# Edge sums in the two column halves of the array, one-hot laid out node by node

### Which function is being tuned?

```python
h = jnp.maximum(_layernorm(x), 0.0)
# first layer: mean of the edge features for each destination node, a linear map, softplus
sums = segment_sum(edge_feats, idx_dst, num_segments=n_nodes)
counts = segment_sum(ones, idx_dst, num_segments=n_nodes)
mean_edge = sums / maximum(counts, 1.0)[:, None]
out = concatenate([h, mean_edge, global_feats[batch]], axis=1)
x = x + softplus(out @ W.T) - log(2)
h = jnp.maximum(_layernorm(x), 0.0)
# second layer: attention over the edges, softmax for each destination node
scores = sum(q[dst] * k[src], axis=1) / sqrt(d)
exp = exp(clip(scores - max_per_dst[dst], -50, 50))
alpha = exp / (segment_sum(exp, dst)[dst] + 1e-9)
x = x + relu(segment_sum(v[src] * alpha[:, None], dst) @ Wp.T + bp + h)
```

### Which lines change?

The one-hot of a group is laid out with the node outside and the tile j inside (it was tile outside, node inside), 64 nodes wide, of which the last 8 are zeros that GpSimd writes once. The sum over j so reads contiguous elements, and the stationary operand of a matmul has a stride of 13 elements. Even tiles are multiplied into PSUM partitions 0 to 63 (the left column half of the array), odd ones into 64 to 127 (the right half). ScalarE copies all 128 partitions, and in place of the transpose a matmul with a fold matrix (two identities one above the other) turns the sums and adds the halves.

```diff
--- before.py
+++ after.py
@@ -141,7 +141,7 @@
 
 
         work = sb("work", [P, 4 * J * P])
-        onehot32 = work[:, 0:RING * J * W].rearrange("p (s j n) -> p s j n", j=J, n=W)
+        onehot32 = work[:, 0:RING * J * WS].rearrange("p (s n j) -> p s n j", j=J, n=WS)
 
 
         rowsT = work[:, 0:J * P].rearrange("p (j e) -> p j e", e=P)
@@ -150,7 +150,8 @@
             for i in range(4))
         onehot = sb("onehot", [P, 2, J, W])
         hot_sum = sb("hot_sum", [P, RING, W], BF16)
-        window_sums = sb("window_sums", [W, 2, P])
+        window_sums = sb("window_sums", [P, 2, P])
+        fold = sb("fold", [P, W])
         tile_top = sb("tile_top", [P, W])
         group_top = sb("group_top", [W, 1])
         drop = sb("drop", [P, W])
@@ -224,6 +225,8 @@
         edges_loaded = [sem(f"edges_loaded{i}") for i in range(RING)]
         const_made = sem("const_made")
         zeroed = sem("zeroed")
+        fold_made = sem("fold_made")
+        margin_cleared = sem("margin_cleared")
         weight_turned = sem("weight_turned")
         weight_copied = sem("weight_copied")
         prep = sem("prep")
@@ -437,6 +440,7 @@
             pool.wait_ge(const_made, 4)
             pool.affine_select(out=ident[:, :], in_=ident[:, :], compare_op=ALU.not_equal, fill=1.0, base=0,
                                pattern=[[-1, P]], channel_multiplier=1).then_inc(const_made, 1)
+            pool.memset(onehot32[:, :, W:WS, :].rearrange("p s n j -> p s (n j)"), 0.0).then_inc(margin_cleared, 1)
             pool.memset(sums_norms[:, :, :], 0.0).then_inc(zeroed, 1)
 
 
@@ -552,8 +556,9 @@
 
                 wait_if(pe, sums_copied, n - lag + 1)
                 for j in range(J):
-                    mm = pe.matmul(pB[0:W, slot, 0:P], onehot32[:, edge_slot, j, :], rows[:, edge_slot, j, :],
-                                   start=(j == 0), stop=(j == J - 1))
+                    half = j % 2 * WS
+                    mm = pe.matmul(pB[half:half + WS, slot, 0:P], onehot32[:, edge_slot, :, j],
+                                   rows[:, edge_slot, j, :], start=(j < 2), stop=(j >= J - 2))
                 mm.then_inc(sums_ready, 1)
 
             def turn_sums(slot, hot_slot, n, lag):
@@ -562,7 +567,8 @@
 
                 wait_if(pe, sums_added, n - lag + 1)
                 pe.matmul(pA[:, slot, W:2 * W], ones16[:, :], hot_sum[:, hot_slot, :], start=True, stop=True)
-                pe.transpose(pA[:, slot, 0:W], window_sums[:, slot, :], ident[0:W, 0:W]).then_inc(sums_turned, 1)
+                pe.matmul(pA[:, slot, 0:W], window_sums[:, slot, :], fold[:, :], start=True, stop=True) \
+                    .then_inc(sums_turned, 1)
 
 
             def turn_h1(p):
@@ -591,6 +597,8 @@
 
 
             pe.wait_ge(weight_copied, 7)
+            pe.wait_ge(margin_cleared, 1)
+            pe.wait_ge(fold_made, 1)
             edge_round(0, first=True)
             with pe.Fori(1, NODE_START) as k:
                 edge_round(k)
@@ -787,7 +795,7 @@
                 act.wait_ge(sums_ready, n + 1)
 
                 wait_if(act, sums_turned, n - lag + 1)
-                act.activation(window_sums[:, slot, :], pB[0:W, slot, 0:P], ACT.Copy).then_inc(sums_copied, 1)
+                act.activation(window_sums[:, slot, :], pB[:, slot, 0:P], ACT.Copy).then_inc(sums_copied, 1)
 
 
             def tile_sums(c):
@@ -1062,6 +1070,7 @@
             dve.wait_ge(weight_turned, 3)
             dve.tensor_copy(Wvp[:, :], pB[:, 0, 0:P]).then_inc(weight_copied, 1)
             dve.tensor_copy(global_part[:, :], pB[:, 0, P:P + 1]).then_inc(weight_copied, 1)
+            dve.tensor_tensor(fold[:, :], ident[:, 0:W], ident[:, WS:WS + W], ALU.add).then_inc(fold_made, 1)
             dve.wait_ge(prep, 11)
             dve.wait_ge(zeroed, 1)
 
@@ -1070,16 +1079,16 @@
 
 
                 wait_if(dve, sums_ready, used)
-                shape = [P, J, W]
-                dve.tensor_tensor(onehot32[:, slot], window_iota[:, :].unsqueeze(1).to_broadcast(shape),
-                                  cols.unsqueeze(2).to_broadcast(shape), ALU.is_equal).then_inc(onehot_ready, 1)
+                shape = [P, W, J]
+                dve.tensor_tensor(onehot32[:, slot, 0:W, :], window_iota[:, :].unsqueeze(2).to_broadcast(shape),
+                                  cols.unsqueeze(1).to_broadcast(shape), ALU.is_equal).then_inc(onehot_ready, 1)
 
             def sum_onehot(slot, n, used):
                 dve.wait_ge(onehot_ready, n + 1)
 
                 wait_if(dve, sums_turned, used)
                 with nc.allow_low_precision(reason="counts of at most 13"):
-                    dve.tensor_reduce(hot_sum[:, slot, :], onehot32[:, slot].rearrange("p j n -> p n j"), AX.X,
+                    dve.tensor_reduce(hot_sum[:, slot, :], onehot32[:, slot, 0:W, :], AX.X,
                                       ALU.add).then_inc(hot_summed, 1)
 
             def add_sums(slot, base, n):
```

### Where does the old version spend its time?

One profiled execution on the slowest core, in us unless ns is written; L12 is line 12 of the kernel. 1 busy time (PEld: TensorE's weight loads), 2 busy tenths in 40 slices (PEclk: granted clock), 3 DMA queues, 4 the chain that ended last, 5 costly groups with the idle time before them and its releaser, 6 DMA issues.

```text
span 2775.3 us, 40106 instructions
## 1 busy us (share of the span) xinstructions
PE 2336.7 (84%) x12275; PEld 2205.1 (79%) x12276; DVE 1434.3 (52%) x2294; ACT 631.6 (23%) x1445; POOL 1612.0 (58%) x1675
## 2 busy tenths in 40 slices
PE   2899999754888888888888888888888888888885
PEld 2788888632888888888888888888888888888885
DVE  3666666583444445444544444454445444444443
ACT  1511111262222222222222222222222222222221
POOL 1000000264777777777777777777777777777732
PEclk7999999875555555555555555555555555555555
DMA  7566666311222222222222222222222222222213
GB/s 151 199 232 224 221 227 222 112 32 45 53 53 53 53 53 53 53 52 53 52 53 53 53 53 53 53 52 53 52 53 53 53 52 53 52 53 52 53 34 83
DMA packets 129309, 226.65 MB, mean 82 GB/s; under 512 B 61856, under 2 KB 87621, under 8 KB 129285
## 3 DMA queue, kind: packets, MB, share of 16 engines
q0 software_dynamic: 51584, 105.75, 14.5%
q1 hardware_dynamic: 77701, 120.60, 14.1%
HBM read 219.83 MB, written 6.40 MB: 82 GB/s over the span
## 4 chain that ended last, share of the span: by engine, by line
POOL 49%; issue 22%; PE 17%; DMA 6%; ACT 3%; DVE 2%; SPq 1%; ACTq 0%; POOLq 0%; DVEq 0%
POOL rows L489 48%; PE pB L555 12%; DMA rows<-h_table,srcs 3%; DMA X<-in_x_dram 2%; DMA rows<-h_table 2%; PE pA L671 1%; PE pD L704 1%; PE pA L565 1%; PE pD L578 1%; ACT onehot L810 1%; ACT onehot L839 1%; ACT onehot L799 0%; ACT rows L925 0%; PE pA L564 0%; PE pC L572 0%
## 5 line engine op out<-in xcount | busy, mean ns | idle before, releaser
L489 POOL DMA_INDIRECT rows<-h_table,srcs x1612 | 1523.0, 945 | 516.0 <-issue 516.0
L704 PEld LDWEIGHTS pD<-work,rows 128*128 128x128 f32 x3224 | 748.3, 334 | 6.7 <-DVE work L1300 1.3
L704 PE MATMUL pD<-work,rows 128*128 128x56 f32 x3224 | 731.3, 402 | 1.1 <-DVE work L1300 1.1
L671 PE MATMUL pA<-ident,rows 128*128 128x128 f32 x1612 | 462.9, 431 | 258.3 <-DMA rows<-h_table,srcs 255.2
L970 ACT ACTIVATE work<-pA 128x512 f32<-128x512 f32 x496 | 256.3, 517 | 1583.5 <-PE pA L671 1583.5
L671 PEld LDWEIGHTS pA<-ident,rows 128*128 128x128 f32 x1612 | 316.0, 239 | 294.2 <-issue 257.8
L555 PE MATMUL pB<-rows,work 128*56 128x128 f32 x3224 | 382.8, 277 | 6.1 <-DVE work L1074 5.8
L555 PEld LDWEIGHTS pB<-rows,work 128*56 128x56 f32 x3224 | 352.3, 131 | 22.6 <-issue 11.0
L679 PE MATMUL pB<-QK,work 128*128 x1612 | 356.7, 420 | 0.7 <-ACT work L970 0.7
L679 PE MATMUL pC<-QK,work 128*128 x1612 | 356.8, 420 | 0.7 <-ACT work L970 0.7
L679 PEld LDWEIGHTS pC<-QK,work 128*128 128x128 f32 x1612 | 351.3, 333 | 1.1 <-issue 1.1
(11 more groups left out here) (149 smaller groups left out, 1684.3 us busy)
## 6 DMA issues: line engine op xcount, KB each, us to landing
rows<-in_edge_attr_dram SPq DMA_DIRECT2D x124, 832.0 KB, 4.4
rows<-h_table,srcs POOLq DMA_INDIRECT x1612
X<-in_x_dram SPq DMA_DIRECT2D x1, 3125.0 KB
h_table<-rows SPq DMA_DIRECT2D x10, 312.5 KB
rows<-h_table SPq DMA_DIRECT2D x10, 312.5 KB
out_dram<-rows SPq DMA_DIRECT2D x10, 312.5 KB
srcs<-in_src_dram SPq DMA_DIRECT2D x124, 6.5 KB, 1.6
QK<-in_dst_dram SPq DMA_DIRECT2D x1, 799.5 KB, 12.7
```

Source lines behind the costliest of these rows:

```text
L489: pool.indirect_dma_start(out=rows[:, slot, j, :], out_offset=None, in_=h_table, in_offset=bass.IndirectOffsetOnAxis(ap=srcs[:, slot, j:j ...
L671: mm = pe.transpose(pA[:, 0, a * P:(a + 1) * P], rows[:, rows_slot, j, :], ident[:, :])
L704: mm = pe.matmul(agg_ps, rows[:, rows_slot, j, :], probs[:, j, :], start=(j == 0), stop=(j == J - 1))
```

### How fast was the old version?

| what | before |
|---|---|
| median of 3 runs | 2776.96 us |
| the profiled execution's own time | 2777.18 us |
| its span | 2775.3 us |
| TensorE busy, whole span | 2336.7 us (84%) |
| VectorE busy | 1434.3 us (52%) |
| ScalarE busy | 631.6 us (23%) |
| GpSimd busy | 1612.0 us (58%) |
| 200 to 300 us (first stage): TensorE / VectorE / ScalarE busy | 93.45 / 67.88 / 17.42 us of 100 |
| the same, granted clock, DMA share, GB/s | 1.00, 0.66, 222 |
| 80 to 90 us (statistics beside the sums): TensorE / VectorE / ScalarE busy | 7.51 / 5.96 / 9.07 us of 10 |
| 700 to 2700 us (second stage): TensorE / GpSimd busy | 1765.04 / 1486.93 us of 2000 |
| the same, granted clock | 0.50 |

### Did it help?

Run time went down by 3.8%.

The changed kernel takes 2670.64 us (median of 4 runs, 2670.0 to 2671.94) against 2777.21 us for the kernel before (4 runs, one more than above): 0.9617 of the time, 95% interval 0.96 to 0.9633, or 106.6 us less. The profiled execution took 2671.94 us, with a span of 2670.1 us.

The account below looks back on a forecast made before the run. The prediction took the loads to become the first stage's limit, with the second stage unchanged: 110 groups x (3.8 - 2.75) us = 115 us less than before. It forecast 2664 us, range 2635 to 2765 us, faster with chance 0.81.

Parts of the forecast that it names:

- TensorE sets the pace of the first stage before, and about 110 groups can gain: First stage, edge sums: TensorE's 3.05 us of sums pace a 3.8 us group; ScalarE's statistics hold the first ten groups.
- The halves overlap, and the sums take about 1.7 us: First stage, TensorE: both column halves work at once; sums between 1.53 and 3.05 us, about 1.7 us with losses at ends.
- The reduce becomes quicker, 0.85 us in place of 1.49: First stage, VectorE: contiguous one-hot reduce takes 0.85 us instead of 1.49, so VectorE falls from 2.7 to 2.05 us a group.
- The loads become the limit, at about 2.75 us a group: First stage: with TensorE and VectorE below them, the edge-row loads set the period, about 2.75 us a group with gaps.
- their floor: First-stage loads: 852 KB a group need 2.53 us at 336 GB/s, the rate put for full DMA share.
- TensorE's own need: First stage: sums about 1.7 us, turn 0.4 us and node work about 0.3 us make some 2.4 us a group.
- The new fold matmul and the larger clear cost under 0.1 us a group, off the path: First stage: fold matmul, larger clear and fold sum together add under 0.1 us a group, off the path.
- The way to the other side: First stage: no overlap, sums stay 3.05 us, some 0.2 us a group added, giving 2799 us; slower was given 0.14.
- The second stage keeps its time: Second stage: bound by the gathers' issue on GpSimd, its time was to stay unchanged.
- the same sum: First stage: 110 groups times the period's fall, 3.8 to 2.75 us, gives 115 us less.
- way between: First stage: TensorE waits for loads, its clock falls to 0.5; near 3.5 us a group, about 2745 us; no chance of its own.

### Why was the prediction right in its time, and which of its steps missed?

The change puts neighbouring matmuls of the edge sums into different column halves of the array and lays the one-hot out with the 13 tiles side by side. It took 106.6 us off (2777.21 to 2670.64 us). The main cause is that matmuls in the two halves run at once: with the same instructions and only their order changed, so that one half gets its seven tiles first and then the other its six, the kernel took 2798.53 us, 128 us more, and the sums of a group 3.22 us instead of 2.08.

The steps, one by one:

- **TensorE sets the pace of the first stage before, and about 110 groups can gain: right.** The sums fell from 3.05 to 2.08 us a group, and the mean period by the same amount, from 3.818 to 2.855 us. The node statistics on ScalarE hold the groups up to the 13th in both kernels, and not the first ten alone; the 14th starts at 114.1 us before and 113.1 us after. 111 groups are left, and times 0.963 us this is 107 us.
- **The halves overlap, and the sums take about 1.7 us: the mechanism right, the size too small.** The sums take 2.08 us. The two matmuls of a pair start 7 ns apart, so they overlap almost fully; but the pairs are 129 to 130 ns apart, where single records were 109 ns apart before. What was missed is the layout: the stationary operand is now read with a stride of 13 elements, and its load takes 227 ns instead of 137 ns for the same 64 columns side by side. With the halves and the old layout (the one-hot with its nodes side by side) the sums took 1.74 us, which is the 1.7 us of the prediction, and the kernel 2635.59 us. So the layout costs 35 us of what the halves bring. With the layout alone, without the halves, the kernel took 2842.56 us, 66 us more than before the change.
- **The reduce becomes quicker, 0.85 us in place of 1.49: about right, and of no use for the time.** It takes 911 ns. VectorE was not the limit before and is not after (72 us busy of 100); and in the kernel with the halves and the old layout it still kept up with a period of 2.52 us, though at 97% busy; only in the nine gaps between groups just before the node work did TensorE wait longer there, 3.6 us in all.
- **The loads become the limit, at about 2.75 us a group: wrong.** This is the step that failed. The period is 2.855 us, and TensorE sets it. With only 6 of the 13 tiles of edge rows loaded for each group, the DMA share fell from 0.86 to 0.48 and the time stayed: 2670.33 us. The loads can go faster than the changed kernel asks: with the halves and the old layout they ran at 336 GB/s and a share of 0.94, at a period of 2.52 us, already a little under the 2.53 us that was put as their floor. That floor took the rate to grow in step with the share; by the same working, 223 GB/s at 66.3% gives 336 GB/s at full share, 295 GB/s at 85.1% gives 347, and 336 GB/s at 93.9% gives 358, or an estimate of 2.4 us a group. TensorE's own need was put at 2.4 us where it is 2.855. Of that 0.455 us, 0.38 us is the sums (2.08 instead of 1.7), and the rest is in the gaps for the turn and the node work (778 ns instead of 0.7 us).
- **The new fold matmul and the larger clear cost under 0.1 us a group, off the path: right in the size, though the fold lies on TensorE's path.** It takes 0.41 us where the transpose took 0.27, and the gap behind the sums is longer by 50 ns in two of four groups, shorter by 84 ns in the third; the mean gap moved by 5 ns. The way to the other side that the prediction named, no overlap and some 0.2 us a group for changing the array's shape and for the fold, has both its parts against it: the 7 ns in a pair and the 5 ns in the mean gap.
- **The second stage keeps its time: right.** Its gathers took 1523.0 us of GpSimd before and 1523.4 after.

The predicted 2664 us was 7 us too low. That the direction and the gain by overlap were right is the mechanism; that the number came so near is in part luck. A limit by the loads that the changed kernel does not reach was put at 2.75 us a group, and TensorE's own pace, which the prediction had too fast by 0.455 us, happened to come out next to it, at 2.855 us. With the prediction's own 2.4 us for TensorE and no such limit, the same sum gives 2623 us.

The prediction's way between, a clock that falls to 0.5 because TensorE waits for loads, did not come: the granted clock stays at 1.00, which is 2.4 GHz, from 150 us to the end of the stage, with TensorE busy 90 to 92% of the time. Between 80 and 100 us, where ScalarE's statistics set the pace and TensorE is busy 7.1 to 7.8 us of 10, the clock was 0.66 and 0.73 in the mean, 1.00 before the change; it cost nothing to be seen there, as the tenth group's sums start at 93.7 us in both kernels.

The Trainium skill, "TensorEngine Tiling (Array Packing)", Key Properties, states that different tiles can load weights and multiply in parallel. The trace agrees: 7 ns between the starts of the two in a pair. The Trainium skill, "SBUF — State Buffer", Door 1: The DMA port swizzle, states that consecutive reads within one 16-byte line of SBUF run at full bandwidth and that each step to a new line costs. By that, a stationary operand whose neighbours lie 13 float32 elements (52 bytes) apart takes a new line for each element, and so does the reduce over the old layout. The runs here agree for both engines: 227 against 137 ns for the weight load, 1407 against 911 ns for the reduce; that the lines are the reason is not shown beyond these times, and where between 4 and 52 bytes the cost begins, no run here shows. The Trainium skill, "TensorE: Matmul & The Clock Gate", LDWEIGHTS (loading the stationary operand), works the load's time out from its number of columns; here 64 columns took 137 or 227 ns by their stride, and the measurement decides.

### What carries over to other kernels?

Where a matmul's output has at most 64 partitions and TensorE sets the pace, send neighbouring matmuls into the two column halves in turn and add the halves afterwards; the order matters as much as the placing (2670.64 us in turn, 2798.53 us one half after the other). A layout has more than one reader: this one made VectorE's reduce 0.58 us quicker, off the path, and TensorE's weight loads slower, on it, and a change of two parts should be timed with each part alone (2635.59, 2842.56 and 2670.64 us for the halves, the layout and both). Here the halves with the old layout are the better kernel, by 35 us. And a DMA share of 0.85 isn't yet a limit: sum up what the busiest engine itself needs in a round, gaps included, before another engine is called the next limit.

### What was not expected of the hardware?

- The stride of the stationary operand: 64 float32 columns load in 137 ns when contiguous and in 227 ns at a stride of 13 elements, and the records of the matmuls behind them are spaced at 109 and 129 to 130 ns. The spacing is the same whether one half works or both.
- Where the left half got its seven tiles first, the spacings at the seam indicate that the right half ran ahead: in the group at 302.29 us, records start at 1395, 1526, 1656 and 1786 ns after the group's first in one series at 130 ns, and at 1401, 1632, 1762 and 1892 ns in another, which begins with the same wide first step, 231 ns, as a group does. If the first series is the left half's, it has its 14 records only with the one at 1786 ns, so the right half's first three records started before the left half's last. The records do not name the half, so this is inferred from the spacing and the count, not shown. It fits that the sums of a group took 3.22 us there and 3.63 us with all 13 tiles in the left half: 0.41 us less, or some three steps of 130 ns.
